# Values' bias folded into the output's bias once, and output transposes evicted by one copy

## The diff under test

In the prologue of the first pass, two matmuls (stationary: a column of the values' bias repeated 128 times; moving: the output's weights) form the bias times the weights on every partition. ScalarE copies it to `xg_t`, which serves as scratch, and GpSimd adds it to `bo_row`. With that the evictions of `ont` add no bias, so each is one copy of the bank of 128x512 instead of two instructions of 128x256.

```diff
     plan += ones(*range(1, NG)) + project(0, 1)
+    if spec:
+        plan += [(3, "use", "bias")]
     plan += [(3, "use", "v", j) for j in range(4)] + [(3, "warm", WARM[1])]
...
+                elif kind == "use" and a[0] == "bias":
+                    eng.wait_ge(sig.misc_free, n("use", 2))
+                    nc.gpsimd.tensor_tensor(bo_row[:, 0, :], bo_row[:, 0, :], xg_t[:, 0, 0:D], ALU.add)
...
+                elif what == "bias":
+                    nc.scalar.activation(xg_t[:, 0, 0:D], bank[:, 0:D], ACT.Copy).then_inc(sig.misc_free, 1)
...
                 elif what == "ont":
-                    for dc in range(DC):
-                        last = nc.scalar.activation(o_t[:, dc, :], bank[:, dc * 2 * P:(dc + 1) * 2 * P],
-                                                    ACT.Identity, bias=v_bias[:, dc:dc + 1])
-                    last.then_inc(sig.misc_free, 1)
+                    nc.scalar.activation(o_t[:, :, :], pair_view(bank), ACT.Copy).then_inc(sig.misc_free, 1)
...
                 elif kind == "late" and a[1] == "ont":
                     eng.wait_ge(sig.late_full, 1)
-                    for dc in range(DC):
-                        last = nc.scalar.activation(o_t_late[:, dc, :], late_bank[0][:, dc * 2 * P:(dc + 1) * 2 * P],
-                                                    ACT.Identity, bias=v_bias[:, dc:dc + 1])
-                    last.then_inc(sig.late_free, 1)
+                    nc.scalar.activation(o_t_late, pair_view(late_bank[0]), ACT.Copy).then_inc(sig.late_free, 1)
...
+                elif what == "bias":
+                    for dc in range(DC):
+                        last = nc.tensor.matmul(bank[:, 0:D], v_bias[:, dc:dc + 1].to_broadcast([P, P]), w_o[:, dc, :],
+                                                start=dc == 0, stop=dc == DC - 1)
```

## The program it belongs to

```python
def _L0_attn_ref(x, Wq, bq, Wkv, bkv, Wo, bo):
    q = x @ Wq.T + bq
    kv = x @ Wkv.T + bkv
    k, v = jnp.split(kv, 2, axis=-1)
    ...
    dots = jnp.where(causal, MASK_VAL, dots)
    attn = jax.nn.softmax(dots, axis=-1)
    out = jnp.einsum('bhij,bhjd->bhid', attn, v)
    out = out.transpose(0, 2, 1, 3).reshape(b, n, d)
    return out @ Wo.T + bo
```

## Baseline

| | |
|---|---|
| time, median of 3 (lowest, highest) | 1371.47 us (1370.71, 1372.22) |
| the profiled execution: its own time, its span | 1372.64 us, 1370.9 us |
| PE (TensorE matmul) busy | 1271.4 us (93%) |
| DVE (VectorE) busy | 1093.2 us (80%) |
| ACT (ScalarE) busy | 940.9 us (69%) |
| POOL (GpSimd) busy | 397.0 us (29%) |
| mean granted TensorE clock, as a share of full | 0.981 |

### Its profile

The page is one execution under the profiler, slowest core; times in us unless marked ns, Lnnn a source line. Parts: engine busy times, 40 slices in busy tenths (PEclk is TensorE's granted clock), DMA queues, the critical chain, the costliest instruction groups (busy, mean ns, idle before and its releaser), DMA issues.

```text
span 1370.9 us, 25088 instructions
## 1 busy us (share of the span) xinstructions
PE 1271.4 (93%) x8693; PEld 602.5 (44%) x8693; DVE 1093.2 (80%) x3527; ACT 940.9 (69%) x1697; POOL 397.0 (29%) x508
## 2 busy tenths in 40 slices
PE   6889999999999999999999999999999999999884
PEld 4433344444454444554444444544444544444332
DVE  6888888778887888878887788878888788779644
ACT  2257777777767677767767777676877677776652
POOL 3223322333223322232323323233223323222111
PEclk9989999999999999999999999999999999999987
DMA  4580433533325434234435333254442243340001
GB/s 133 105 166 13 71 70 58 101 71 73 69 42 100 90 70 70 51 66 96 70 59 101 66 74 65 48 101 89 70 70 49 35 100 70 58 70 32 1 1 34
DMA packets 57833, 95.18 MB, mean 69 GB/s; under 512 B 8353, under 2 KB 51489, under 8 KB 51745
## 3 DMA queue, kind: packets, MB, share of 16 engines
q1 hardware_dynamic: 55664, 92.30, 35.8%
q10 hardware_dynamic: 2032, 1.19, 0.3%
HBM read 59.91 MB, written 33.55 MB: 68 GB/s over the span
## 4 chain that ended last, share of the span: by engine, by line
PE 60%; DVE 22%; ACT 6%; issue 4%; DVEq 3%; DMA 2%; POOL 1%; SPq 1%; ACTq 0%; POOLq 0%
PE o_bank L1322 15%; PE s L1303 14%; PE st L1288 12%; DVE s L1014 9%; PE misc L1205 6%; PE misc L1189 4%; PE misc L1197 4%; DVE max_full L1018 3%; ACT probs L863 3%; PE misc L546 3%; DVEq L1025 2%; DVE xn L522 2%; ACT q_stack L850 2%; DVE stats L513 1%; DVE o_tok L1111 1%
## 5 line engine op out<-in xcount | busy, mean ns | idle before, releaser
L863 ACT ACTIVATE probs<-st 128x512 f32<-128x512 f32 (+1 forms) x1216 | 632.9, 581 | 192.8 <-PE st L1288 121.9
L1014 DVE CUSTOM_DVE_ANT_0 s<-s,causal 128x128 f32<-128x128 f32 (+3 forms) x1024 | 493.1, 502 | 132.2 <-PE s L1303 127.3
L1303 PE MATMUL s<-k_stack,q_stack 96*128 96x512 bf16 (+3 forms) x1536 | 494.0, 332 | 35.4 <-DVE max_full L1018 13.3
L1288 PE MATMUL st<-q_stack,k_stack 108*128 108x512 bf16 (+3 forms) x1536 | 486.3, 330 | 11.8 <-ACT probs L863 11.3
L1018 DVE TENSOR_REDUCE max_full<-s 128x1 f32<-128x512 f32 x512 | 349.6, 683 | 46.2 <-PE s L1303 45.9
L1322 PE MATMUL o_bank<-probs,v_aug 128*17 128x512 f32 (+3 forms) x3072 | 325.8, 496 | 5.6 <-POOL probs L737 5.3
L1303 PEld LDWEIGHTS s<-k_stack,q_stack 96*128 96x128 bf16 x1536 | 149.7, 98 | 364.8 <-DVE max_diag L1014 162.1
L737 POOL TENSOR_SCALAR_AFFINE_SELECT probs<-probs 128x512 f32<-128x512 f32 x256 | 163.2, 638 | 468.4 <-ACT probs L863 468.0
L1288 PEld LDWEIGHTS st<-q_stack,k_stack 108*128 108x128 bf16 x1536 | 150.1, 98 | 103.7 <-ACT probs L863 38.6
L749 POOL TENSOR_TENSOR qk<-qk,parts 128x512 f32<-128x512 f32 x64 | 75.0, 1172 | 285.5 <-ACT parts L823 285.5
L1014 DVE DVE_READ_ACCUMULATOR2_ANT max_diag<- 128x1 f32 x1024 | 143.3, 140 | 0.0
(11 more groups left out here) (115 smaller groups left out, 881.4 us busy)
## 6 DMA issues: line engine op xcount, KB each, us to landing
part_dram<-parts SPq DMA_DIRECT2D x128, 192.0 KB, 2.8
k_stack<-part_dram SPq DMA_DIRECT2D x186, 128.0 KB, 7.0
q_stack<-part_dram SPq DMA_DIRECT2D x31, 384.0 KB, 5.1
x_all<-x SPq DMA_DIRECT2D x16, 512.0 KB, 11.4
q_stack<-part_dram SPq DMA_DIRECT2D x31, 256.0 KB, 7.4
out<-x_all SPq DMA_DIRECT2D x7, 1024.0 KB, 11.5
q_stack<-part_dram SPq DMA_DIRECT2D x33, 128.0 KB, 9.0
k_stack<-part_dram SPq DMA_DIRECT2D x12, 64.0 KB, 2.9
```

Source lines behind the costliest of these rows:

```text
L863: nc.scalar.activation(probs[:, g % 2, h - part:h + 1, 0:width], st_bank[i % 3][:, 0:share * width] .rearrange("p (h c) -> p h c", c=width ...
L1014: nc.vector.tensor_tensor_reduce(out=bank, in0=bank, in1=causal[:, CW - width:CW], scale=1.0, scalar=-BIG, op0=ALU.add, op1=ALU.max, accum ...
L1288: score = nc.tensor.matmul(st_bank[i % 3][:, part * width:(part + 1) * width], k_stack[0:KROWS + MROWS, hg, h, jb * P:(jb + 1) * P], q_sta ...
L1303: nc.tensor.matmul(s_bank[u % 3][:, 0:width], q_stack[0:KROWS, hm, h, ib * P:(ib + 1) * P], k_stack[0:KROWS, hm, h, j0:j0 + width], start= ...
```

## Forecast, written ahead of the run

The prediction took TensorE, busy for 93% of the span, as the limit in the steady part. Gains of 1.7 us there and 0.5 us in the last batch, with 0 for the prologue, made 2.2 us less: 1369.2 us, range 1366.6 to 1371.9 us.

## Timing with the edit

Change in run time: -0.18%.

| | before | after |
|---|---|---|
| time, median of 20 runs each (lowest, highest) | 1371.78 us (1369.96, 1372.58) | 1369.09 us (1367.42, 1372.14) |
| ratio after / before, 95% interval | | 0.9982 (0.9976 to 0.9988) |
| the profiled execution: its own time, its span | 1372.64 us, 1370.9 us | 1367.42 us, 1365.7 us |
| PE busy | 1271.4 us | 1268.6 us |
| ACT busy | 940.9 us | 933.6 us |

The change makes the kernel 0.18% faster: 2.5 us by the ratio, between 1.6 and 3.3 us. The two profiled executions are 5.2 us apart, twice as much as the medians, so the trace of one execution of each does not show the size of the effect by itself.

What follows compares the result with a forecast made beforehand.

Steps and rivals of the forecast that it cites:

- the highest chance: Whole kernel: 0.57 for a time within 0.2%, against 0.34 for faster by over 0.2% and 0.09 for slower.
- the two parts of the sum: Evictions of `o_t` on the chain of waits: 1.7 us less in the steady part, 0.5 us less in the last batch.
- The size of one eviction: Each eviction of `o_t`: a pair takes 0.84 us, one copy 0.60 us, so the bank is free 0.24 us sooner.
- Which evictions count: Steady part: some 14 waits bound the gain at 3.4 us; one of four evictions per batch counts, 7 x 0.24 = 1.7 us.
- The end: Last batch: two more evictions of `o_t` lie on the chain of waits, 0.5 us less.
- The sum: Whole kernel: 1.7 us from the steady part and 0.5 us from the last batch, 2.2 us less.
- The prologue: Values and warm-up, before the first scores: up to 3 us later, still before TensorE's DMA wait at 34.67 us; counted 0 us.
- The way to the other side: Prologue's chain 1 us longer, steady gain taken up by VectorE's maxima: 1372.5 us; no chance of its own, slower had 0.09.

## Review

### Why the prediction was right

The main cause. Each finished pair of tiles leaves its bank 0.24 us sooner, and in batches 1 to 6 one of these evictions, and in the last batch two, set the time at which TensorE can go on; that takes 1.9 us off the stretch between two events that all the kernels have, the first and the sixtieth of ScalarE's 64 evictions of the sums with the values (`o_raw`; the first is just behind the prologue, the sixtieth behind step 1 of the last batch). Of the kernel before that stretch was 1172.64 to 1172.71 us in three executions; with the whole change it was 1170.78 and 1170.80 us, and with the one-copy evictions and nothing else 1170.74 us. With only the new work in the prologue it was 1172.74 us. The measured gain is 2.5 us, between 1.6 and 3.3 us; 2.2 us had been predicted. The ratio of 0.9982 lies within 0.2%, which had been given the highest chance. That the median, 1369.09 us, lies 0.1 us from the predicted 1369.2 us is in part luck: the two parts of the sum each missed by about 0.2 us, in opposite directions, and the kernel before has a median of 1371.78 us over 20 runs, not the 1371.47 us of three runs that stood before the prediction.

Point by point:

- **The size of one eviction** was taken as 0.84 us for the pair with a bias against 0.60 us for one copy, 0.24 us. It came out so: 0.60 us at the first place looked at, and TensorE's wait behind the third eviction of batch 1 fell from 0.68 to 0.44 us.
- **Which evictions count.** The waits behind `o_t` bounded the gain at 3.4 us, and the chain of waits, on which one of four evictions of a batch lay, made it 7 x 0.24 = 1.7 us for the steady part. The measured steps are those, with one more in the last batch: 1.9 us. The six waits of the next projection's matmuls for such an eviction fell from 4.1 to 2.6 us, 0.25 us each.
- **The end.** Two evictions of `o_t` at the end of the last batch were counted at 0.24 us each, 0.5 us. About half of it came. In the chain of the kernel before, three times over, 0.91 to 0.92 us lay between the transposes and their products at each of the two places. In both traces of the changed kernel it was 0.69 us at the first and 0.87 to 0.88 us at the second: with the eviction shorter, work of TensorE itself ends there last, scores at the first place and other transposes at the second. That is 0.26 us. The time behind the sixtieth eviction as a whole can't show it: it was 102.2 to 102.3 us in three executions of the kernel before and 101.0 and 102.2 us in two of the changed one, and over ten traces of the kernels tried it ran from 101.0 to 102.9 us, with and without the new evictions.
- **The sum** was 2.2 us less. What the traces bear out is 1.9 us and 0.26 us at the end, about 2.1 us.
- **The prologue** was counted at 0, since TensorE waits for a DMA behind it. With only the new prologue work the ratio was 0.9994 (0.9986 to 1.0003), so nothing is shown beyond 0, and up to 1.9 us less is not excluded. The delay itself was overstated: the prediction had the second value projection wait until the keys' eviction ended at 24.87 us, and everything end up to 3 us later. With the new work alone it did not wait but started at 23.18 us, the new matmuls took 0.86 us, and the warm-up ended at 31.77 us instead of 31.0 us.
- **The way to the other side**, a prologue 1 us longer and a steady gain taken up by VectorE, did not come: in each batch the step of 0.20 to 0.24 us stayed, so VectorE's maxima did not take it back.

What misled for a while was the pair of traces. They were 5.2 us apart where the medians are 2.7 us apart. Of the 5.2 us, 2.1 lay in the prologue, where the first scores of the changed kernel ran at 2.4 GHz and those of the kernel before at 1.2 GHz. The theory that the new work had shortened TensorE's idle time and so kept the clock up fell: the new work alone left 2.65 us of idle time and half the clock, and ended the prologue as early (93.95 us). Three executions of the kernel before ended it at 94.50 to 96.07 us and two of the changed one at 93.94 and 96.21 us. Single executions of the same kernel differ there by as much as the two kernels did, so the 2.1 us can't be put down to the change.

Where the 0.24 us come from: with the two instructions of an eviction kept but made plain copies, each took 388 ns instead of 476 ns on average and the pair 0.66 us instead of 0.84 us, and 1.43 of the 1.84 us of that stretch were gained. So about three quarters of the gain come from the eviction having no bias and a quarter from its being one instruction. No run had Identity without a bias, but a group of the kernel before speaks for the bias operand and against the function: Identity with two per-partition columns, bias and scale, took 777 ns for 128x512 where a plain copy took 601 ns, twice the 88 ns for two columns. The Trainium skill, page "ScalarE: Activation LUTs", section "What ACT_TABLE_LOAD costs", has it that each per-partition pointer operand adds about 93 ns to an instruction; the 88 ns measured here agree. The same section of the Trainium skill has it that instructions back to back overlap by about 93 ns; the pair of plain copies took 0.66 us, 0.10 us less than twice the 0.38 us of a single one in the prologue, which agrees.

Left open: the 2.5 us of the times against the 2.1 us of the traces is within the interval, and the whole change with a warm-up of 7 instead of 20 matmuls took 3.7 us less than before (2.2 to 5.1), more than any theory here expects.

### What to carry to other kernels

A per-partition bias that is added at every eviction costs time each time, here 88 ns an instruction; where it passes only through linear steps (here the rows of the softmax sum to 1), it can be folded into a later bias once. A gain of that kind is worth what it is at the places where the chain of waits passes through the eviction: count those, not all evictions, and look up which other work stands just behind it. And compare two traces at marks that both have: a difference that grows in equal steps, batch by batch, is the change's, while a jump in a stage that waits for DMAs has to be seen in a second execution before it is explained.

### What the runs showed of the hardware that was not expected

- The same program ended its prologue between 94.50 and 96.07 us in three executions, while the 1172.7 us behind it agreed within 0.07 us. The spread comes between 35 and 96 us: the first scores started at 34.47 to 34.67 us in all three. In 60 to 95 us the DMA engines were busy for 92 to 93% of the time and the granted clock was 0.85 in each of the three; what makes the difference is open.
- The granted clock of the first scores (35 to 38 us) was 1.00 in the two traces where TensorE had idled for 1.12 and 1.52 us ahead of them, and 0.50 to 0.67 in the nine where it had idled for 2.31 to 4.83 us. In the first trace of the whole change the idle time was that short because the matmuls of 18.5 to 22 us ran at half the clock (0.52) and ended 1.7 us later; in the second they ran at full clock and it was 2.92 us.
- Thirteen more warm-up matmuls in the kernel before, work whose result nobody uses, gave 2.3 us (ratio 0.9983, 0.9974 to 0.9991), about as much as the whole change. The prologue of its one trace ended at 91.10 us, over 3 us ahead of each of the three of the kernel before.
